# Summing gated expert outputs on TensorE in four pieces instead of adding halves on GpSimd first

## The chip, the cores and the metric

The kernel runs on one core of a Trainium2 chip. The time is the device time of one execution in microseconds (us), as the median of the runs. A profiled execution gives the trace from which the rows below are taken.

## The reference

A transformer block over x of 16 sequences, 512 tokens, 128 features, all in float32. Attention and a mixture-of-experts layer both read the same normalised x, and both are added to x:

```
x = L0_attn_x
xn = _layernorm(x, axis=-1)
x = x + _L0_attn_ref(xn, ...) + _L0_ffn_ref(xn, ...)
```

The attention has 16 heads of width 8 and blocks of 64 tokens; the first block's queries see all keys, the others their own block and its neighbours. The mixture of experts splits the 128 features of a token into 8 heads of 16, and routes each head's piece on its own to the best 2 of 16 experts (16 to 64, Gelu, back to 16):

```
h = x @ Wm + bm
t = h.reshape(bs * L_ * H, HD)
w = jax.nn.softmax(t @ expert_emb, axis=-1)
topw, topi = jax.lax.top_k(w, K)
hmid = jax.nn.gelu(jnp.einsum('td,edi->tei', t, W1) + b1, approximate=False)
eo = jnp.einsum('tei,eio->teo', hmid, W2) + b2
comb = (sel * topw[:, :, None]).sum(axis=1)
out = comb.reshape(bs, L_, d) @ Wo + bo
```

Here `sel` are the two chosen rows of `eo`. The kernel computes all 16 experts and multiplies by gates that are zero for the experts not chosen.

## The kernel before, in words

The work is done sequence by sequence ("batch" below, 16 of them), and each engine has its own program; they meet at counting semaphores. A batch has two phases, and the batches are interleaved: the Gelu phase of batch b+1 follows the softmax phase of batch b.

**The Gelu phase** has 16 steps (PAIRS). In each, TensorE computes two groups of hidden values into the two halves of `ring` (`hidden`, L940), attention scores in chunks for the row maxima (`score_chunks`, L920) and, three steps later, the second expert layer of an earlier pair (`second`, L953). ScalarE takes `ring` through Gelu (L567) into `arena`. VectorE takes the maxima (L699) and multiplies the second layer's output by its gates (`gate_half`, L731), which leaves `gated`: 16 tiles of 128 by 512, of which tile 2j and tile 2j+1 are the two units (expert halves) of head number j in the program's order. The rest of the previous batch's attention, its output projection, and the projections of the next batch lie between these.

**The softmax phase** has 8 pairs of slots, named (g, n) with g from 0 to 7 and n 0 or 1. In each slot TensorE computes shifted scores into half n of `ring` (`shifted`, L979: 20 matmuls for n = 0, 12 for n = 1), and ScalarE takes their exponential (L552: 1024 columns for n = 0, 768 for n = 1). The wait ahead of `shifted(g, n)` is for the exponential of (g-1, n), since it frees the half of `ring`. Ahead of (4, 0) there is one more wait, for a transfer that SyncE's queue issues (`m_in`, rows of the maxima into `q_st`). Behind the shifted scores of a slot stands at most one piece of other work, a filler, written out by hand in `softmax_phase`: the last pieces of `second`, parts of `combine` (L965), and the attention of heads 0 to 7 with their probabilities (`attend(0, ...)`, L995), key block by key block. Behind the last slot come the remaining key blocks, then `turn_gates` (L895), which transposes the next batch's gates that VectorE's routing chain has made (its last instruction is L672), and then the first `hidden` of the next Gelu phase.

**Combining.** `combine` sums, for each head, over the experts' partitions with a matrix of ones (`head_sum`) into `c_bank`. GpSimd first adds the two units of each head in place (`add_halves`, L473), so that `combine` has 8 tiles to read: two groups of four heads, each in two token halves of 256 columns, four matmuls a call. ScalarE copies the sum to `combT` (L556) between the exponentials of (7, 0) and (7, 1); the output projection reads it in the next phase. GpSimd also splits the projections t, q and k into bfloat16 parts (L443 to L446), and its additions lie around them. SyncE's queue issues the DMAs that restack these parts, in a fixed order.

Of the kernel before, what the change touches and what calls it, by code (L numbers as in the profile page):

```python
# [8 lines left out]
ALU = mybir.AluOpType  # L9
# [3 lines left out]
B, N, D = 16, 512, 128  # L13
# [6 lines left out]
FH, FD = 8, 16  # L20
# [17 lines left out]
PAIRS = GROUPS // 2  # L38
# [57 lines left out]
def place(use):  # L96

    if use in PLACE:
        return PLACE[use]
    kind, n = use  # L100
    return {"ch": (S, S), "sec": (U, G)}[kind][n % 2]
# [74 lines left out]
def program(nc, x, first, weights, rows, biases, w1b1, minus_d, zeros_d, ones_d, out):  # L176
    with ExitStack() as ctx:
# [6 lines left out]
        def sem(name):  # L184
            return ctx.enter_context(nc.semaphore(name))
# [7 lines left out]
        head_sum = weights_sb[:, 5 * D + NTILE * 32:].rearrange("p (k o) -> p k o", o=32)  # L193
# [17 lines left out]
        gated = sb("gated", [P, 2 * FH, N])  # L211
# [45 lines left out]
        s_bank, c_bank = chunks[:, 0, :], chunks[:, 1, :]  # L257
# [21 lines left out]
        g_full, g_free = sem("g_full"), sem("g_free")  # L279
# [2 lines left out]
        banks = (s_bank, c_bank, u_bank, g_bank)  # L282
        full, free = (s_full, c_full, u_full, g_full), (s_free, c_free, u_free, g_free)
        hid_ready, prob_ready = sem("hid_ready"), sem("prob_ready")
        halves_added = sem("halves_added")
        residual_ready, y_out = sem("residual_ready"), sem("y_out")
        dve_done, act_done, pool_done = sem("dve_done"), sem("act_done"), sem("pool_done")

# [137 lines left out]
        @block.gpsimd  # L426
        def _(pool):
            step, var_s, xr_s, t_in_s, q_in_s, k_in_s = (Count() for _ in range(6))
            uses = Uses()

            def link(ins):

                ins.then_inc(pool_done, 1)
                pool.wait_ge(pool_done, step.up())

            def power():
                pool.wait_ge(var_ready, var_s.up())
                nc.gpsimd.tensor_tensor(rstd[:, :], var_eps[:, :], minus_half[:, :], ALU.pow).then_inc(rstd_ready, 1)  # L438

            zeros = zero_col[:, :].broadcast_to([P, N])  # L440

            def split(src, parts, done):
                link(nc.gpsimd.tensor_tensor(parts[:, 0, :], src, zeros, ALU.add))  # L443
                link(nc.gpsimd.tensor_tensor(qk_tmp[:, :], src, parts[:, 0, :], ALU.subtract))
                link(nc.gpsimd.tensor_tensor(parts[:, 1, :], qk_tmp[:, :], zeros, ALU.add))
                ins = nc.gpsimd.tensor_tensor(parts[:, 2, :], qk_tmp[:, :], parts[:, 1, :], ALU.subtract)  # L446
                ins.then_inc(done, 1)
                pool.wait_ge(done, split_s[done.name].up())

            split_s = {done.name: Count() for done in (t_split, q_split, k_split)}  # L450

            def split_t():
                wait(pool, t_in, t_in_s.now)
                t_in_s.up(16 * NTERM)
                pool.wait_ge(u_free, uses.full("t"))
                split(t32[:, :], t_parts, t_split)

            def split_q():
                wait(pool, q_in, q_in_s.now)
                q_in_s.up(16 * NTERM)  # L460
                pool.wait_ge(g_free, uses.full("q"))
                split(q32[:, :], q_parts, q_split)

            def split_k():
                wait(pool, k_in, k_in_s.now)
                k_in_s.up(16 * NTERM)
                pool.wait_ge(u_free, uses.full("k"))
                split(k32[:, :], k_parts, k_split)

            def add_halves(j):  # L470

                pool.wait_ge(g_free, uses.full(("sec", 2 * j + 1)))
                nc.gpsimd.tensor_tensor(gated[:, 2 * j, :], gated[:, 2 * j, :], gated[:, 2 * j + 1, :],  # L473
                                        ALU.add).then_inc(halves_added, 1)

            def softmax_phase(more):
                uses.phase(uses_of_softmax(more))
                add_halves(FH - 2)
                add_halves(FH - 1)
                pool.wait_ge(xr_in, xr_s.up(16))  # L480
                for j in range(NT):
                    ins = nc.gpsimd.tensor_tensor(y[:, j, :], y[:, j, :], bo_sb[:, :], ALU.add)  # L482
                ins.then_inc(residual_ready, 1)

            def gelu_phase(with_out, early):
                uses.phase(uses_of_gelu(with_out, early))
                if early:
                    power()
                for j in range(FH - 2):
                    add_halves(j)  # L490
                    if early and j == 2:
                        split_t()
                    if early and j == 3:
                        split_q()
                    if early and j == 4:
                        split_k()

            def prologue():
                link(nc.gpsimd.memset(zero_col[:, :], 0.0))
                link(nc.gpsimd.memset(minus_half[:, :], -0.5))  # L500
                for p in range(2):
                    nc.gpsimd.memset(k_st[p][:, :, :].bitcast(U32), 0).then_inc(cleared, 1)
                power()
                pool.wait_ge(const_in, 16 * 2)
                nc.gpsimd.tensor_tensor(bo_sb[:, :], bo_two[:, 0:D], bo_two[:, D:2 * D], ALU.add).then_inc(made, 1)
                pool.wait_ge(made, N_MADE)
                uses.phase(USES_FIRST)
                t_in_s.up(16 * NTERM)
                split_s[t_split.name].up()
                split_q()  # L510
                split_k()
                gelu_phase(False, True)

            def body(b, p, more, more2, more3):
                softmax_phase(more)
                if more:
                    gelu_phase(True, more2)

            over_batches(prologue, body)

        @block.scalar
        def _(act):
            ring_s, hid_s = Count(), Count()
            uses = Uses()
# [19 lines left out]
            def softmax_phase(more):  # L544
                logits_free = uses.full("logits") if more else 0
                uses.phase(uses_of_softmax(more))
                for g in range(NG):
                    for n in range(2):
                        act.wait_ge(ring_full, ring_s.up())
                        at = n * UNIT_WIDTH[0]  # L550
                        src = ring[:, n, :, :].rearrange("p a n -> p (a n)")[:, 0:UNIT_WIDTH[n]]
                        nc.scalar.activation(prob_half[g // 4][:, g % 4, at:at + UNIT_WIDTH[n]], src,  # L552
                                             ACT.Exp).then_inc(prob_ready, 1)
                        if g == 7 and n == 0:
                            act.wait_ge(c_full, uses.full("comb"))
                            nc.scalar.activation(combT[:, :], c_bank[:, :], ACT.Identity).then_inc(c_free, 1)  # L556
                    if more and g == 2:
                        gate_exp(logits_free)
# [294 lines left out]
        def _(pe):  # L853
            mm = nc.tensor.matmul

            xn_s, gate_s, hid_s, prob_s, added_s, t_in_s, q_in_s, k_in_s, m_in_s, mx_s, clear_s = (Count() for _ in range(11))
            uses = Uses()

            def claim(use):
# [95 lines left out]
                if tok.stop == N:  # L955
                    ins.then_inc(full[at], 1)

            def combine(group, tok):

                if tok.start == 0:  # L960
                    if group == 0:
                        claim("comb")
                    pe.wait_ge(halves_added, added_s.up(FH // 2))
                for q in range(4):
                    ins = mm(c_bank[32 * q:32 * (q + 1), tok], head_sum[:, group, :], gated[:, 8 * group + 2 * q, tok],  # L965
                             start=(group == 0 and tok.start == 0), stop=(group == 1), skip_group_check=True)
                if group == 1 and tok.stop == N:
                    ins.then_inc(c_full, 1)

            def shifted(g, n, p):  # L970
# [65 lines left out]
            def softmax_phase(p, more):  # L1036
                uses.phase(uses_of_softmax(more))
                turn_max(1)
                for g in range(NG):
                    if g % 4 == 0:  # L1040
                        pe.wait_ge(m_in[g // 4], m_in_s.at(16 * 6))
                    for n in range(2):
# [13 lines left out]
                            second(PAIRS - 1, early_half)  # L1056
                        if (g, n) == (3, 0):
                            second(PAIRS - 1, late_half)
                        if (g, n) == (4, 1):
                            pe.wait_ge(prob_ready, prob_s.at(8))  # L1060
                            attend(0, [0, 1])
                        if (g, n) == (5, 0):
                            attend(0, [2])
                        if (g, n) == (5, 1):
                            combine(1, early_half)
                        if (g, n) == (6, 0):
                            attend(0, [3])
                        if (g, n) == (6, 1):
                            combine(1, late_half)
                        if (g, n) == (7, 0):  # L1070
                            attend(0, [4])
                        if (g, n) == (7, 1):
                            attend(0, [5, 6, 7])
                if more:
                    turn_gates()
                att0_free[0], comb_free[0] = uses.full("att0"), uses.full("comb")
# [150 lines left out]
```

## Time and profile before

| what | value |
|---|---|
| median of the runs | 1066.91 us (1066.91 to 1068.81, 3 runs) |
| the profiled execution's own time | 1066.35 us |
| its span, first to last instruction | 1064.2 us |
| TensorE busy | 993.2 us, 93% |
| VectorE busy | 862.2 us, 81% |
| ScalarE busy | 796.9 us, 75% |
| GpSimd busy | 430.6 us, 40% |
| mean granted TensorE clock | 0.987 |

The span is the stretch that the trace covers; 2.15 us of the profiled execution's own time lie outside it. Busy times are the union of an engine's instructions. On TensorE a matmul's end is modelled, and neighbouring matmuls overlap in the rows, so the start of the next group says more of what a group costs than its own duration. A row "x32" in a timeline counts instructions; a float32 matmul of the program shows as two.

### The profile page before, as it was taken

How to read it: one execution, taken by the hardware profiler on the slowest of the kernel's cores; microseconds unless marked ns; L12 is line 12 of the kernel's file. 1: busy time of each engine (PE TensorE's matmuls, PEld its weight loads, DVE VectorE, ACT ScalarE, POOL GpSimd, SP SyncE). 2: the span in 40 equal slices, each digit the busy share in tenths (PEclk: the TensorE clock that was granted, in tenths of full speed). 3: DMA queues.
4: the chain of work that ended last, by engine and by line, in shares of the span. 5: the costliest groups of instructions: out<-in, count | busy, mean ns of one | idle time of the engine just before them, and what ended most of it. 6: DMA issues, size and time to landing. Idle time of an engine off the chain costs nothing.

```text
span 1064.2 us, 44326 instructions
## 1 busy us (share of the span) xinstructions
PE 993.2 (93%) x19776; PEld 485.6 (46%) x19776; DVE 862.2 (81%) x1540; ACT 796.9 (75%) x882; POOL 430.6 (40%) x405
## 2 busy tenths in 40 slices
PE   2799999999999999999999999999999999999997
PEld 1345444454444545445454444545445454444534
DVE  8788788887888788788887888888788887888781
ACT  2488686877868678696877968778696877968784
POOL 5172451715326172441715326172351715326121
PEclk8699999999999999999999999999999999999999
DMA  4955658464684745658465684745657565674720
GB/s 101 166 103 121 128 103 161 70 144 97 116 167 78 148 92 120 136 103 160 71 132 109 111 172 70 154 96 119 134 103 141 90 134 107 111 164 71 152 55 22
DMA packets 114195, 123.21 MB, mean 116 GB/s; under 512 B 19059, under 2 KB 80883, under 8 KB 113892
## 3 DMA queue, kind: packets, MB, share of 16 engines
q1 hardware_dynamic: 114006, 120.38, 57.5%
q8 instruction: 156, 2.56, 1.0%
q14 instruction: 33, 0.27, 0.1%
HBM read 10.29 MB, written 4.19 MB: 14 GB/s over the span
## 4 chain that ended last, share of the span: by engine, by line
PE 63%; DVE 18%; ACT 14%; issue 3%; POOL 1%; DMA 0%; SPq 0%; ACTq 0%; DVEq 0%; POOLq 0%
PE ring L940 14%; ACT arena L552 10%; PE u_bank L953 7%; DVE part_max L699 6%; PE chunks L920 6%; PE g_bank L953 6%; PE u_bank L995 5%; DVE gated L731 4%; PE ring L979 4%; PE g_bank L995 4%; PE u_bank L876 3%; PE u_bank L1030 3%; DVE v_dg L689 2%; ACT L552 2%; PE chunks L965 2%
## 5 line engine op out<-in xcount | busy, mean ns | idle before, releaser
L567 ACT ACTIVATE arena<-ring 128x1024 f32<-128x1024 f32 x512 | 498.3, 1022 | 231.2 <-PE ring L940 231.2
L473 POOL TENSOR_TENSOR gated<-gated 128x512 f32<-128x512 f32 x128 | 174.9, 1366 | 429.0 <-DVE gated L731 426.7
L699 DVE TENSOR_REDUCE part_max<-chunks 128x16 f32<-128x1024 f32 (+1 forms) x256 | 278.6, 1088 | 63.1 <-PE chunks L920 62.3
L940 PE MATMUL ring<-t_st,w_st 99*32 99x512 bf16 x4096 | 278.1, 383 | 10.7 <-DMA t_st<-t_parts 10.5
L552 ACT ACTIVATE arena<-ring 128x1024 f32<-128x1024 f32 (+1 forms) x256 | 217.5, 929 | 4.3 <-PE ring L979 0.5
L940 PEld LDWEIGHTS ring<-t_st,w_st 99*32 99x32 bf16 x4096 | 115.0, 96 | 197.7 <-issue 104.5
L953 PE MATMUL g_bank<-arena,weights 128*32 128x512 f32 (+1 forms) x1152 | 138.7, 553 | 0.0
L953 PE MATMUL u_bank<-arena,weights 128*32 128x512 f32 x1024 | 137.0, 601 | 0.0
L979 PE MATMUL ring<-q_st,k_st 64*64 64x64 bf16 (+2 forms) x4096 | 106.7, 217 | 19.3 <-ACT arena L552 16.2
L731 DVE SCALAR_TENSOR_TENSOR gated<-g_bank,first,gated 128x512 f32<-128x512 f32 x128 | 95.8, 748 | 27.4 <-PE g_bank L953 24.9
L731 DVE SCALAR_TENSOR_TENSOR gated<-u_bank,first,gated 128x512 f32<-128x512 f32 x128 | 95.8, 749 | 26.3 <-PE u_bank L953 24.2
L979 PEld LDWEIGHTS ring<-q_st,k_st 64*64 64x64 bf16 x4096 | 69.4, 106 | 104.2 <-ACT arena L552 71.7
L920 PE MATMUL chunks<-k_st,q_st 64*64 64x192 bf16 (+1 forms) x2560 | 99.9, 249 | 8.6 <-DVE part_max L699 6.6
L920 PEld LDWEIGHTS chunks<-k_st,q_st 64*64 64x64 bf16 x2560 | 47.9, 106 | 117.3 <-issue 88.8
L482 POOL TENSOR_TENSOR y<-y,bo 128x128 f32<-128x128 f32 x64 | 27.3, 458 | 96.3 <-DMA y<-in_x 96.3
L995 PE MATMUL u_bank<-arena,v_dg 128*32 128x64 f32 (+3 forms) x1664 | 65.4, 285 | 0.0
L995 PE MATMUL g_bank<-arena,v_dg 128*32 128x64 f32 (+3 forms) x1664 | 57.9, 282 | 0.1
L680 DVE COPY gates<-chunks 128x512 f32<-128x512 f32 x32 | 20.7, 686 | 33.7 <-PE chunks L895 33.7
L995 PEld LDWEIGHTS g_bank<-arena,v_dg 128*32 128x32 f32 x1664 | 37.4, 110 | 14.4 <-issue 2.5
L438 POOL TENSOR_TENSOR rstd<-var_eps,minus_half 128x4 f32<-128x4 f32 x16 | 16.3, 1019 | 67.8 <-DVE var_eps L619 67.8
L965 PE MATMUL chunks<-gated,weights 128*32 128x256 f32 x512 | 40.9, 391 | 0.0
L953 PEld LDWEIGHTS u_bank<-arena,weights 128*32 128x32 f32 x1024 | 26.1, 109 | 29.3 <-issue 26.4
(115 smaller groups left out, 1139.0 us busy)
## 6 DMA issues: line engine op xcount, KB each, us to landing
gated<-gates SPq DMA_DIRECT2D x256, 256.0 KB, 5.4
t_st<-t_parts SPq DMA_DIRECT2D x96, 128.0 KB, 4.5
q_st<-q_parts SPq DMA_DIRECT2D x96, 128.0 KB
k_st<-k_parts SPq DMA_DIRECT2D x96, 128.0 KB, 2.9
xt<-in_x SPq DMA_DIRECT2D x16, 256.0 KB, 5.0
y<-in_x SPq DMA_DIRECT2D x16, 256.0 KB, 3.9
out<-y SPq DMA_DIRECT2D x16, 256.0 KB, 5.6
q_st<-m_parts SPq DMA_DIRECT2D x192, 4.0 KB, 1.8
```

What stands on the lines that cost most here:

```text
L473: nc.gpsimd.tensor_tensor(gated[:, 2 * j, :], gated[:, 2 * j, :], gated[:, 2 * j + 1, :], ALU.add).then_inc(halves_added, 1)
L552: nc.scalar.activation(prob_half[g // 4][:, g % 4, at:at + UNIT_WIDTH[n]], src, ACT.Exp).then_inc(prob_ready, 1)
L567: nc.scalar.activation(hid[:, gi % G_RING, :, :], ring[:, gi % 2, :, :], ACT.Gelu).then_inc(hid_ready, 1)
L699: nc.vector.tensor_reduce(part_max[:, g % 4, to:to + 2 * n].rearrange("p (a n) -> p a n", a=2), src, AX.X, ALU.max).then_inc(s_free, 1)
L731: nc.vector.scalar_tensor_tensor(gated[:, n, :], banks[at][:, :], b2col[:, n % 2:n % 2 + 1], gated[:, n, :], ALU.add, ALU.mult).then_inc(f ...
L876: ins = mm(banks[at][cols, :], weight[:, cols], xnT[:, :], start=True, stop=True)
L920: ins = mm((s_bank, c_bank)[crossed][HALF * half:HALF * (half + 1), col:col + width], q_st[p][rows, g, qb * BZ:(qb + 1) * BZ], k_st[p][row ...
L940: ins = mm(ring[32 * q:32 * (q + 1), gi % 2, a, :], w1_st[:, t * P + 32 * q:t * P + 32 * (q + 1)], t_st[p][:, h, :], start=True, stop=True)
L953: ins = mm(banks[at][32 * a:32 * (a + 1), tok], w2_sb[:, t, :], hid[:, slot, a % 2, tok], start=True, stop=True)
L965: ins = mm(c_bank[32 * q:32 * (q + 1), tok], head_sum[:, group, :], gated[:, 8 * group + 2 * q, tok], start=(group == 0 and tok.start == 0 ...
L979: ins = mm(ring[HALF * half:HALF * (half + 1), n, bank, c0:c0 + width], k_st[p][rows, g, m * BZ:(m + 1) * BZ], q_st[p][rows, g, lo:lo + wi ...
L995: ins = mm(banks[at][32 * q:32 * (q + 1), lo:lo + width], v_dg[:, V_ORDER.index(m), 4 * grp + q, :], prob_half[grp][:, q, col + off:col + ...
```

## The change

GpSimd's `add_halves` goes, with its semaphore. `combine` takes a piece number instead of a group: pieces 0 and 1 are the two units of the first four heads, pieces 2 and 3 those of the other four, and all are accumulated in the same bank. So there are 8 calls a batch where there were 4. They stand in other slots of the softmax phase, two key blocks of `attend` move behind the last slot, and ScalarE's copy of the sum moves behind its last exponential.

```
-            def add_halves(j):
-                pool.wait_ge(g_free, uses.full(("sec", 2 * j + 1)))
-                nc.gpsimd.tensor_tensor(gated[:, 2 * j, :], gated[:, 2 * j, :], gated[:, 2 * j + 1, :],
-                                        ALU.add).then_inc(halves_added, 1)
...
-                        if g == 7 and n == 0:
+                        if g == 7 and n == 1:
                             act.wait_ge(c_full, uses.full("comb"))
                             nc.scalar.activation(combT[:, :], c_bank[:, :], ACT.Identity).then_inc(c_free, 1)
...
-            def combine(group, tok):
+            def combine(piece, tok):
+                group, unit = divmod(piece, 2)
                 if tok.start == 0:
-                    if group == 0:
+                    if piece == 0:
                         claim("comb")
-                    pe.wait_ge(halves_added, added_s.up(FH // 2))
+                    if group == 1:
+                        pe.wait_ge(free[place(("sec", PAIRS - 2 + unit))], uses.full(("sec", PAIRS - 2 + unit)))
                 for q in range(4):
-                    ins = mm(c_bank[32 * q:32 * (q + 1), tok], head_sum[:, group, :], gated[:, 8 * group + 2 * q, tok],
-                             start=(group == 0 and tok.start == 0), stop=(group == 1), skip_group_check=True)
-                if group == 1 and tok.stop == N:
+                    ins = mm(c_bank[32 * q:32 * (q + 1), tok], head_sum[:, group, :],
+                             gated[:, 8 * group + 2 * q + unit, tok],
+                             start=(piece == 0 and tok.start == 0), stop=(piece == 3), skip_group_check=True)
+                if piece == 3 and tok.stop == N:
                     ins.then_inc(c_full, 1)
...
+                        if (g, n) == (3, 1):
+                            combine(1, early_half)
+                        if (g, n) == (4, 0):
+                            combine(1, late_half)
                         if (g, n) == (4, 1):
                             pe.wait_ge(prob_ready, prob_s.at(8))
                             attend(0, [0, 1])
                         if (g, n) == (5, 0):
                             attend(0, [2])
                         if (g, n) == (5, 1):
-                            combine(1, early_half)
+                            combine(2, early_half)
                         if (g, n) == (6, 0):
-                            attend(0, [3])
+                            combine(2, late_half)
                         if (g, n) == (6, 1):
-                            combine(1, late_half)
+                            combine(3, early_half)
                         if (g, n) == (7, 0):
-                            attend(0, [4])
+                            combine(3, late_half)
                         if (g, n) == (7, 1):
-                            attend(0, [5, 6, 7])
+                            attend(0, [3, 4, 5, 6, 7])
```

TensorE's program around slot (4, 0), before. The L979 rows are shifted scores: the first row ends those of (3, 1), the next seven are those of (4, 0) and (4, 1), and L995 is attention.

```order
L979 MATMUL ring<-q_st,k_st 64x192 x2
L979 MATMUL ring<-q_st,k_st 64x128 x8
L979 MATMUL ring<-q_st,k_st 64x64 x8
L979 MATMUL ring<-q_st,k_st 64x128 x4
L979 MATMUL ring<-q_st,k_st 64x64 x4
L979 MATMUL ring<-q_st,k_st 64x192 x4
L979 MATMUL ring<-q_st,k_st 64x64 x2
L979 MATMUL ring<-q_st,k_st 64x192 x2
L995 MATMUL u_bank<-arena,v_dg 32x128 x4
L995 MATMUL u_bank<-arena,v_dg 32x192 x4
```

The same place now, where the line of the shifted scores is L968, that of `combine` L953, and that of attention L984.

```order
L968 MATMUL ring<-q_st,k_st 64x192 x2
L953 MATMUL chunks<-gated,weights 32x256 x4
L968 MATMUL ring<-q_st,k_st 64x128 x8
L968 MATMUL ring<-q_st,k_st 64x64 x8
L968 MATMUL ring<-q_st,k_st 64x128 x4
L953 MATMUL chunks<-gated,weights 32x256 x4
L968 MATMUL ring<-q_st,k_st 64x64 x4
L968 MATMUL ring<-q_st,k_st 64x192 x4
L968 MATMUL ring<-q_st,k_st 64x64 x2
L968 MATMUL ring<-q_st,k_st 64x192 x2
L984 MATMUL u_bank<-arena,v_dg 32x128 x4
L984 MATMUL u_bank<-arena,v_dg 32x192 x4
```

The two slots (3, 1) and (4, 0), which had no filler, now hold a `combine` call each.

TensorE's program from the end of slot (7, 1) on, before: attention of key blocks 5, 6 and 7, then the gates' transposes and the first hidden values.

```order
L979 MATMUL ring<-q_st,k_st 64x192 x2
L995 MATMUL u_bank<-arena,v_dg 32x64 x4
L995 MATMUL u_bank<-arena,v_dg 32x192 x4
L995 MATMUL u_bank<-arena,v_dg 32x64 x4
L995 MATMUL u_bank<-arena,v_dg 32x192 x4
L995 MATMUL u_bank<-arena,v_dg 32x64 x4
L995 MATMUL u_bank<-arena,v_dg 32x128 x4
L895 MATMUL chunks<-first,gate_two 128x128 x8
L940 MATMUL ring<-t_st,w_st 32x512 x8
```

And now (L881 are the gates' transposes).

```order
L968 MATMUL ring<-q_st,k_st 64x192 x2
L984 MATMUL u_bank<-arena,v_dg 32x64 x4
L984 MATMUL u_bank<-arena,v_dg 32x192 x4
L984 MATMUL u_bank<-arena,v_dg 32x64 x4
L984 MATMUL u_bank<-arena,v_dg 32x192 x4
L984 MATMUL u_bank<-arena,v_dg 32x64 x4
L984 MATMUL u_bank<-arena,v_dg 32x192 x4
L984 MATMUL u_bank<-arena,v_dg 32x64 x4
L984 MATMUL u_bank<-arena,v_dg 32x192 x4
L984 MATMUL u_bank<-arena,v_dg 32x64 x4
L984 MATMUL u_bank<-arena,v_dg 32x128 x4
L881 MATMUL chunks<-first,gate_two 128x128 x8
```

Four groups of attention matmuls, those of key blocks 3 and 4, have come in ahead of the gates' transposes; their former slots (6, 0) and (7, 0) hold `combine` calls.

## Rows read from the trace of the kernel before

**Rows 1.** The page: busy time by engine, and the chain that ended last
```profile
PE 993.2 (93%) x19776; PEld 485.6 (46%) x19776; DVE 862.2 (81%) x1540; ACT 796.9 (75%) x882; POOL 430.6 (40%) x405
...
PE 63%; DVE 18%; ACT 14%; issue 3%; POOL 1%; DMA 0%; SPq 0%; ACTq 0%; DVEq 0%; POOLq 0%
```

**Rows 2.** Ninth batch of the chain in order of time: start us, us, what
```profile
597.11 1.63 ACT arena L552 x2
...
599.20 0.68 PE u_bank L995 x16
599.88 0.35 PE ring L979 x20
600.23 0.57 PE u_bank L995 x8
...
601.15 0.57 PE chunks L965 x8
...
604.83 1.34 PE u_bank L995 x48
```

**Rows 3.** TensorE timeline, ninth batch: start us, us, engine, line, [idle before <-releaser]
```profile
597.09 0.42 PE L979 MATMUL ring<-q_st,k_st 64*64 64x64 bf16 x12
598.17 0.42 PE L979 MATMUL ring<-q_st,k_st 64*64 64x128 bf16 x20 [0.66 <-ACT arena L552]
598.78 0.42 PE L979 MATMUL ring<-q_st,k_st 64*64 64x64 bf16 x12 [0.19 <-ACT arena L552]
...
604.42 0.42 PE L979 MATMUL ring<-q_st,k_st 64*64 64x64 bf16 x12
604.76 1.41 PE L995 MATMUL u_bank<-arena,v_dg 128*32 128x64 f32 x48
606.11 1.09 PE L895 MATMUL chunks<-first,gate_two 128*128 128x128 f32 x8
607.13 0.61 PE L940 MATMUL ring<-t_st,w_st 99*32 99x512 bf16 x8
```

**Rows 4.** ScalarE's timeline, end of the same phase
```profile
604.89 0.59 ACT L556 ACTIVATE combT<-chunks 128x512 f32<-128x512 f32 x1
...
606.20 1.28 ACT L567 ACT_TABLE_LOAD   x1
607.79 1.03 ACT L567 ACTIVATE arena<-ring 128x1024 f32<-128x1024 f32 x1 [0.31 <-PE ring L940]
```

**Rows 5.** VectorE's timeline, end of the same phase
```profile
603.47 1.22 DVE L672 TENSOR_TENSOR gate_two<-z,top 128x1024 f32<-128x1024 f32 x1
```

**Rows 6.** Groups by line and shape: xcount | busy us, mean ns | idle before
```profile
L473 POOL TENSOR_TENSOR gated<-gated 128x512 f32<-128x512 f32 x128 | 174.9, 1366 | 429.0 <-DVE gated L731 426.7
...
L965 PE MATMUL chunks<-gated,weights 128*32 128x256 f32 x512 | 40.9, 391 | 0.0
```

**Rows 7.** GpSimd and SyncE timelines, end of the next Gelu phase
```profile
645.99 1.16 POOL L446 TENSOR_TENSOR q_parts<-qk_tmp,q_parts 128x512 bf16<-128x512 f32 x1
...
652.31 1.91 SPq L321 DMA_DIRECT2D q_st<-q_parts  x3
```

**Rows 8.** Who TensorE waited for: us in total, times, longest us
```profile
PE chunks L920 <- DVE part_max L699: 6.6, 16, 1.3
...
PE ring L979 <- DMA q_st<-m_parts: 1.8, 3, 0.7
```

**Rows 9.** TensorE's timeline, attention of the other heads, next phase
```profile
611.71 1.08 PE L995 MATMUL g_bank<-arena,v_dg 128*32 128x64 f32 x32
612.61 1.05 PE L940 MATMUL ring<-t_st,w_st 99*32 99x512 bf16 x16
```

**Rows 10.** TensorE's timeline, slot (4, 0) of the last batch
```profile
1040.94 0.92 PE L979 MATMUL ring<-q_st,k_st 64*64 64x128 bf16 x32 [0.41 <-DMA q_st<-m_parts]
```

**Rows 11.** One line's instructions: duration ns min/median/max
```profile
L652 DVE TENSOR_TENSOR gates<-gate_two,top x32: 691/930/946, 20.9 to 983.4; 128x512 f32<-128x512 f32 x32
```

**Rows 12.** A Gelu phase: length, busy PE, PEld, DVE, ACT, POOL, clock, DMA
```profile
607.20:653.30 46.10, 44.86 (x798) 21.02 (x798) 38.52 (x73) 32.16 (x36) 21.34 (x21) 1.00 0.60 119
```

More of the change, by code:

```diff
@@ L284, in program @@
         hid_ready, prob_ready = sem("hid_ready"), sem("prob_ready")
-        halves_added = sem("halves_added")
         residual_ready, y_out = sem("residual_ready"), sem("y_out")
@@ L468, in split_k @@
                 split(k32[:, :], k_parts, k_split)
-            def add_halves(j):
-                pool.wait_ge(g_free, uses.full(("sec", 2 * j + 1)))
-                nc.gpsimd.tensor_tensor(gated[:, 2 * j, :], gated[:, 2 * j, :], gated[:, 2 * j + 1, :],
-                                        ALU.add).then_inc(halves_added, 1)
             def softmax_phase(more):
                 uses.phase(uses_of_softmax(more))
-                add_halves(FH - 2)
-                add_halves(FH - 1)
                 pool.wait_ge(xr_in, xr_s.up(16))
@@ L488, in gelu_phase @@
                     power()
[L489 to L496, printed above, removed]
+                    split_t()
+                    split_q()
+                    split_k()
             def prologue():
@@ L854, in _ @@
             mm = nc.tensor.matmul
-            xn_s, gate_s, hid_s, prob_s, added_s, t_in_s, q_in_s, k_in_s, m_in_s, mx_s, clear_s = (Count() for _ in range(11))
+            xn_s, gate_s, hid_s, prob_s, t_in_s, q_in_s, k_in_s, m_in_s, mx_s, clear_s = (Count() for _ in range(10))
             uses = Uses()
```

## The prediction

> **What bounds the kernel now.** I read the page first. TensorE is busy 93% of the span and holds 63% of the chain that ended last [rows 1], so an edit that adds TensorE work is free only where TensorE stands waiting. Next comes the chain in order of time through the softmax phase of the ninth batch [rows 2]; the other batches show the same picture, but for a few where a transfer was late. Up to 598.74 the chain is ScalarE's: two exponentials take 1.63 us. From slot (4, 1) on it is TensorE's and stays there: shifted scores 0.35, filler 0.57, again and again, so a pair of slots with two fillers takes 2 x (0.35 + 0.57) = 1.84 us, longer than ScalarE's 1.63. A filler of two attention blocks took 0.68, and the three blocks behind the last slot 1.34. The phase thus has two regimes: a place around (4, 0) where TensorE waits for exponentials, and everything behind it, where TensorE sets the pace. The timeline shows how large the hole is [rows 3]: (3, 1) starts at 597.09 and needs 0.35, (4, 0) starts only at 598.17 after 0.66 idle, (4, 1) at 598.78 after another 0.19. (A wait counted from the modelled end of a matmul comes out shorter than one counted from the 0.35 that a slot takes in the chain; I count by starts.) Behind the last slot the three attention blocks run from 604.76 to 606.11, the gates' transposes to 607.13, and then the first hidden values.
>
> Who else could hold the end of the phase? ScalarE has its copy of the sum, the last exponential and the table load behind it until 606.20 + 1.28 = 607.48, and then waits 0.31 for TensorE's hidden values [rows 4]. VectorE's routing chain ends with L672 at 603.47 + 1.22 = 604.69 [rows 5], 1.42 us before TensorE comes to the transposes that wait for it. Both are ahead of TensorE.
>
> **The change, part by part.**
>
> GpSimd's additions: 128 of 1366 ns, 174.9 us of GpSimd time [rows 6]. GpSimd is busy 40% and spends most of the time around them waiting for VectorE. What it does next, the splits of t, q and k, comes earlier, but nobody takes that up: the q split of the shown phase ended at 645.99 + 1.16 = 647.15, while SyncE's queue came to its restacking only at 652.31 [rows 7], since its DMAs stand in a fixed order. So an earlier split starts no transfer earlier, and this part is worth 0. If SyncE's order were not in the way it would still feed only the next softmax phase, in whose wait list transfers have 1.8 us in all [rows 8]. That is its upper bound as a gain.
>
> The new `combine` calls: four more a batch, each 4 matmuls of 256 columns. One as a filler costs 0.57 from the end of a slot to the next [rows 2].
> - In (3, 1): 597.09 + 0.35 + 0.57 = 598.01, still before 598.17, where the exponential of (3, 0) lets (4, 0) go. Cost 0. If that cover were gone it would be 0.57.
> - In (4, 0): 598.17 + 0.35 + 0.57 = 599.09, where (4, 1) started at 598.78. Cost 0.31. ScalarE cannot take that back, since from here on TensorE's 1.84 a pair exceeds its 1.63, so the whole train behind starts 0.31 later. The gap that the call fills there is 0.61 - 0.35 = 0.26. Bounds: 0.45 - 0.26 = 0.19, if the call costs what the same number of columns costs behind the last slot (below), and 0.64 - 0.19 = 0.45, by the duration that such a filler's row shows and the idle time that (4, 1) shows [rows 3].
> - In (6, 0) and (7, 0): a `combine` call takes the place of an attention block. Both are 0.57 in such a slot. Cost 0 there.
>
> The attention of key blocks 3 and 4 behind the last slot: the same 256 columns a block, next to others of its kind. The blocks 4 and 5 of the other heads ran from 611.71 to 612.61, 0.90 for two [rows 9], and three blocks, one of them smaller, took 1.34 [rows 2], 0.45 each. Two blocks of 0.45 would be 0.90; part of the 0.90 is entering from work of another kind, which the tail already pays, so I take 0.87. Bounds: 0.80, and 2 x 0.57 = 1.14, if they cost what they did as fillers. TensorE goes straight on to the transposes, so all of it is on the path.
>
> ScalarE's copy of the sum, 0.59 [rows 4], behind the last exponential: that exponential comes earlier against its scores, and copy and table load end about 0.3 later than before, while the hidden values for Gelu come 1.2 later. Its reader, the output projection, is half a phase away, and the transposes into the same bank come over a microsecond behind it. 0.
>
> Waits: `combine` no longer waits for GpSimd. The two new waits, for VectorE's release of the last two gated tiles, stand at (5, 1) and (6, 1), while the matmuls that feed those tiles end behind (3, 0), several slots before; all of TensorE would be queued behind these waits, but they are met by then.
>
> The Gelu phase starts from TensorE's end of the softmax phase for ScalarE and VectorE alike, so the delay goes through it unchanged.
>
> Sum for an ordinary batch: 0.31 + 0.87 = 1.18 us, times 15 = 17.7. In the last batch (4, 0) was held only 0.41 by a transfer [rows 10], so the two early pieces cost up to 2 x 0.57 - 0.41 = 0.73; I take 0.5, with the tail 1.4. Together 19.1 us on the profiled execution's own 1066.35 us (its span of 1064.2 and the 2.15 around it): 1085.4. The median of the runs is 0.56 higher, 1086.0 by that. I take 1085.7.
>
> **A rule against the row.** VectorE's L652 takes 930 ns at the median and 691 at the least [rows 11]; it runs twice a batch beside GpSimd's additions, so the additions seem to hold it up by 0.24 us. The Trainium skill's page "SBUF — State Buffer" says that a VectorE instruction with two SBUF inputs and a GpSimd instruction that reads SBUF exclude each other for a whole instruction (section "SBUF: two separate sides"). By that rule the change frees VectorE; the trace agrees in direction, at 0.24 us rather than a whole instruction. If all of it were on the path it would give back 2 x 0.24 x 15 = 7.2 us and the sum would be 1078.5. By the rows it gives nothing, since that chain ends 1.42 us before anyone waits for it.
>
> **The rivals.**
> - *The routing chain held the end of the phase, and the change is faster.* The place is the wait of the gates' transposes for L672. If it decided there, TensorE's extra 1.18 would be free and the freed VectorE would give 0.48 a batch: 1066.9 - 7.2 = 1059.7. It decides only if the chain ended 1.42 us later than the rows show; against it stands the trace in every batch.
> - *The Gelu phase takes the delay up, no change.* In its 46.10 us TensorE is busy 44.86 [rows 12], idle 1.24, above all in waits for VectorE's maxima, 6.6 us in the whole trace [rows 8]. If these came from arrears of VectorE out of the softmax phase, the later start would fill them: 15 x 1.24 = 18.6 of the 19.1 would come back, 1067 by the median. Against it: VectorE idles just ahead of that phase, waiting for TensorE, so it has no arrears to work off.
> - *Nothing hides.* All four calls cost 0.57 on the path, 2.28 a batch, 36.5 us: 1103.4; the busy time of today's 64 calls, 40.9 [rows 6], as a second price gives 1107.8. Needs TensorE not to wait at (4, 0); the 0.66 says it does.
> - *The tail costs filler prices.* 0.31 + 1.14 = 1.45 a batch, 23.2 + 0.2: 1090.3.
> - *The late transfer.* The maxima land close ahead of (4, 0), and three times TensorE waited for them, 0.7 at the longest [rows 8]. With the hole filled such a wait moves nothing new, but its frequency may change: 0.5 us a batch, 4 batches, +2: 1087.7.
>
> **How the numbers follow.** The forecast 0.76 (1083.5 to 1087), the filler-priced tail 0.07, the late transfer 0.06, nothing hides 0.04, Gelu phase takes it up 0.04, the routing chain 0.03. For the range: the first three and part of the partial ones, 1083 to 1090, with 0.11 outside for the distant rivals and a little for sizes that miss: about 0.8 inside. Within 0.2% (2.1 us) is what a measurement can tell from no change. Slower 0.93, same 0.04, faster 0.03.
>
> **What the profile of the changed kernel would show.** (4, 0) 1.08 us behind (3, 1) as before, (4, 1) some 0.31 later with no idle time ahead of it, attention behind the last slot 2.2 us long instead of 1.34, the stretch between the same points of two batches 65.1 instead of 63.9, 16 x 8 `combine` calls, L652's like at 0.69. Wrong would be: idle time on TensorE in slots (5, 0) to (7, 1), which would mean ScalarE sets the pace after all; a transposes' wait for VectorE; or waits for VectorE in the Gelu phase that are shorter than before.

## The result, and the profile after

The changed kernel takes 1091.24 us at the median (1090.90 to 1091.78, 4 runs) against 1066.96 for the kernel before: slower by a factor of 1.0223, with a 95% interval of 1.0210 to 1.0236, or 24.3 us. The prediction said slower, 1085.7 us, 1083 to 1090. The direction and the two costs on TensorE that it named were right; the time lies 1.2 us above the range. One term is missing from its sum: what GpSimd's moved instructions do to VectorE in the Gelu phase.

The page of the changed kernel, its span and the same lines as [rows 1]:

```profile
span 1089.4 us, 45176 instructions
...
PE 1025.6 (94%) x20288; PEld 499.7 (46%) x20288; DVE 857.8 (79%) x1540; ACT 798.2 (73%) x882; POOL 256.8 (24%) x277
...
PE 70%; DVE 19%; ACT 6%; issue 3%; POOL 1%; DMA 1%; SPq 1%; DVEq 0%; POOLq 0%
```

TensorE's share of the ending chain has gone from 63% to 70%, that of ScalarE from 14% to 6%. Around slot (4, 0) the chain now runs through TensorE, since the call nearly fills its idle time there. ScalarE still releases the slot: the exponential that it waits for ends 0.15 us ahead of it in both traces.

**The softmax phase went as worked out.** TensorE's timeline of the ninth batch (start us, us, engine, line, tiles; L968 are the shifted scores, L953 `combine`, L984 attention), to be read beside [rows 3]:

```profile
610.76 0.42 PE L968 MATMUL ring<-q_st,k_st 64*64 64x64 bf16 x12
611.11 0.64 PE L953 MATMUL chunks<-gated,weights 128*32 128x256 f32 x8
611.84 0.42 PE L968 MATMUL ring<-q_st,k_st 64*64 64x128 bf16 x20
612.20 0.64 PE L953 MATMUL chunks<-gated,weights 128*32 128x256 f32 x8
612.76 0.42 PE L968 MATMUL ring<-q_st,k_st 64*64 64x64 bf16 x12
613.11 0.75 PE L984 MATMUL u_bank<-arena,v_dg 128*32 128x128 f32 x16
613.79 0.42 PE L968 MATMUL ring<-q_st,k_st 64*64 64x128 bf16 x20
...
618.39 0.42 PE L968 MATMUL ring<-q_st,k_st 64*64 64x64 bf16 x12
618.74 2.29 PE L984 MATMUL u_bank<-arena,v_dg 128*32 128x64 f32 x80
620.95 1.10 PE L881 MATMUL chunks<-first,gate_two 128*128 128x128 f32 x8
621.98 0.61 PE L926 MATMUL ring<-t_st,w_st 99*32 99x512 bf16 x8
```

The `combine` call at 611.11 stands in the old hole, and (4, 0) at 611.84 comes 1.08 us after (3, 1) at 610.76, exactly as before: that call is free. From (4, 0) to (4, 1) it is now 612.76 - 611.84 = 0.92 us, where it was 0.61: 0.31 as predicted. The attention behind the last slot runs from 618.74 to 620.95, 2.21 against 1.35: 0.86 more, predicted 0.87. From the phase's first shifted scores to the gates' transposes it is 17.28 us against 16.12.

ScalarE's side, as [rows 4]: its wait for TensorE's hidden values has grown from 0.31 to 1.19 us, so it was not near the path.

```profile
620.18 1.28 ACT L553 ACT_TABLE_LOAD   x1
622.65 1.03 ACT L553 ACTIVATE arena<-ring 128x1024 f32<-128x1024 f32 x1 [1.19 <-PE ring L926]
```

**What is missing lies in the Gelu phase.** The first shifted scores of the ninth and the tenth batch, before, and then after:

```profile
589.99 0.80 PE L979 MATMUL ring<-q_st,k_st 64*64 64x128 bf16 x32
...
653.89 0.80 PE L979 MATMUL ring<-q_st,k_st 64*64 64x128 bf16 x32
```

```profile
603.67 0.80 PE L968 MATMUL ring<-q_st,k_st 64*64 64x128 bf16 x32
...
669.01 0.80 PE L968 MATMUL ring<-q_st,k_st 64*64 64x128 bf16 x32
```

653.89 - 589.99 = 63.90 us a batch before, 669.01 - 603.67 = 65.34 after: 1.44 more, of which the softmax phase has 1.17. Counted from the gates' transposes on, every TensorE group of the Gelu phase starts within 0.04 us of where it did before, up to the logits (L885 before, L871 now), which start 0.27 later, as does everything behind them. The logits are the router's scores, from which the gates of the next batch are made. They wait for a bank that VectorE has to release with its second `gated` multiplication of the stretch. Ahead of that, VectorE splits the row maxima into bfloat16 parts, once for each half of a batch; below, "the split" is the last instruction of this, for the first half. Here are that split, the two multiplications behind it, the GpSimd instruction that ran when the split began, and the logits, before (VectorE L722, L731; GpSimd L443):

```profile
643.20 0.49 DVE L722 TENSOR_TENSOR m_parts<-m_tmp,m_parts 32x128 bf16<-32x128 f32 x1
643.73 0.75 DVE L731 SCALAR_TENSOR_TENSOR gated<-u_bank,first,gated 128x512 f32<-128x512 f32 x1
...
645.53 0.74 DVE L731 SCALAR_TENSOR_TENSOR gated<-g_bank,first,gated 128x512 f32<-128x512 f32 x1
...
642.51 1.04 POOL L443 TENSOR_TENSOR q_parts<-q,zero_col 128x512 bf16<-128x512 f32 x1
...
646.41 1.08 PE L885 MATMUL g_bank<-first,t 128*32 128x128 f32 x32
```

And after (VectorE L708, L717; GpSimd L445):

```profile
658.06 0.76 DVE L708 TENSOR_TENSOR m_parts<-m_tmp,m_parts 32x128 bf16<-32x128 f32 x1
658.85 0.75 DVE L717 SCALAR_TENSOR_TENSOR gated<-u_bank,first,gated 128x512 f32<-128x512 f32 x1
...
660.65 0.74 DVE L717 SCALAR_TENSOR_TENSOR gated<-g_bank,first,gated 128x512 f32<-128x512 f32 x1
...
657.51 1.16 POOL L445 TENSOR_TENSOR q_parts<-qk_tmp,q_parts 128x512 bf16<-128x512 f32 x1
...
661.53 1.08 PE L871 MATMUL g_bank<-first,t 128*32 128x128 f32 x32 [0.39 <-DVE gated L717]
```

The split, two SBUF inputs of 32 by 128, takes 0.49 us before and 0.76 after. In both it ends a moment behind the GpSimd instruction: 642.51 + 1.04 = 643.55 and 643.20 + 0.49 = 643.69, 0.14 apart; 657.51 + 1.16 = 658.67 and 658.06 + 0.76 = 658.82, 0.15 apart. It looks as if the split waited until GpSimd's instruction is over; the experiments below test that. Counted from the gates' transposes, GpSimd's q split starts at 33.1 us where it started at 36.4, and it is its last instruction now, met earlier in its course, that stands in the way.

The logits start 0.14 us behind the end of the second multiplication in both traces: 645.53 + 0.74 = 646.27 and 646.41 before, 660.65 + 0.74 = 661.39 and 661.53 after. So VectorE set their start in the kernel before too, although only the row of after shows a wait (0.39), since before TensorE's other work lasted until then. The chain in order of time of the kernel before says the same. It runs through VectorE's split and the instructions behind it, and comes back to TensorE at the logits:

```profile
643.20 0.50 DVE m_parts L722
...
643.73 0.75 DVE gated L731
644.48 1.13 DVE part_max L699
645.61 0.67 DVE gated L731
...
646.41 1.08 PE g_bank L885 x32
```

The prediction read this chain in the softmax phase only ([rows 2]).

Where the additions themselves had been in the way (L652, [rows 11]; the same line is L638 now) the hold is gone, 691 ns at the median where it was 930, and that buys nothing, as foreseen:

```profile
L638 DVE TENSOR_TENSOR gates<-gate_two,top x32: 691/691/695, 21.0 to 1005.4; 128x512 f32<-128x512 f32 x32
```

The profiled execution is 25.2 us longer than that of before. 15 x 1.17 + 1.08 for the softmax phases and 15 x 0.27 for the maxima give 22.7. Another 1.4 us (with one 0.27 of these in it) lie ahead of the first softmax phase: the granted clock stood at 0.5 of full speed for 23.9 us in both traces, but rose 46.4 us into the span instead of 44.2. In three batches in the middle stand single stalls of 0.4 to 0.75 us, one for a late transfer and two inside a group of shifted scores, without anything that the profile names:

```profile
477.12 0.33 PE L968 MATMUL ring<-q_st,k_st 64*64 64x64 bf16 x10
477.72 0.27 PE L968 MATMUL ring<-q_st,k_st 64*64 64x192 bf16 x2 [0.26 <-issue]
```

The trace of before has one late transfer, 0.47 us, and one batch in which the split of the maxima took 0.83. The rest is in the output projection of the last batch, where the clock fell 8.7 us ahead of the end instead of 6.3.

### The profile page after: what moved, and what is told of

Same layout as the page of the kernel before. It is cut to its first block, busy times and chain, and to the rows that moved or that the text cites. A ratio compares the mean times of both kernels' runs of the same rounds, so it can differ in the third digit from the quotient of the medians.

```text
span 1089.4 us, 45176 instructions
## 1 busy us (share of the span) xinstructions
PE 1025.6 (94%) x20288; PEld 499.7 (46%) x20288; DVE 857.8 (79%) x1540; ACT 798.2 (73%) x882; POOL 256.8 (24%) x277
## 4 chain that ended last, share of the span: by engine, by line
PE 70%; DVE 19%; ACT 6%; issue 3%; POOL 1%; DMA 1%; SPq 1%; DVEq 0%; POOLq 0%
PE ring L926 14%; PE u_bank L939 7%; PE g_bank L939 7%; PE ring L968 7%; PE chunks L953 7%; DVE part_max L685 6%; PE chunks L906 6%; PE u_bank L984 5%; DVE gated L717 4%; PE g_bank L984 4%; PE u_bank L1019 3%; PE u_bank L862 3%; ACT arena L538 2%; DVE v_dg L675 2%; ACT L538 2%
## 5 line engine op out<-in xcount | busy, mean ns | idle before, releaser
L968 PEld LDWEIGHTS ring<-q_st,k_st 64*64 64x64 bf16 x4096 | 69.6, 106 | 105.9 <-ACT arena L538 60.1
L717 DVE SCALAR_TENSOR_TENSOR gated<-g_bank,first,gated 128x512 f32<-128x512 f32 x128 | 95.8, 748 | 28.1 <-PE g_bank L939 25.6
L717 DVE SCALAR_TENSOR_TENSOR gated<-u_bank,first,gated 128x512 f32<-128x512 f32 x128 | 95.8, 749 | 26.7 <-PE u_bank L939 24.7
L968 PE MATMUL ring<-q_st,k_st 64*64 64x64 bf16 (+2 forms) x4096 | 107.3, 217 | 7.9 <-ACT arena L538 4.4
L442 POOL TENSOR_TENSOR t_parts<-t,zero_col 128x512 bf16<-128x512 f32 x15 | 15.6, 1039 | 314.6 <-DVE t L615 314.6
L953 PE MATMUL chunks<-gated,weights 128*32 128x256 f32 x1024 | 81.8, 391 | 0.0
L984 PE MATMUL u_bank<-arena,v_dg 128*32 128x64 f32 (+3 forms) x1664 | 58.8, 283 | 0.0
L984 PE MATMUL g_bank<-arena,v_dg 128*32 128x64 f32 (+3 forms) x1664 | 57.9, 282 | 0.0
L984 PEld LDWEIGHTS g_bank<-arena,v_dg 128*32 128x32 f32 x1664 | 37.5, 110 | 14.0 <-issue 2.5
L984 PEld LDWEIGHTS u_bank<-arena,v_dg 128*32 128x32 f32 x1664 | 36.6, 109 | 8.2
L939 PEld LDWEIGHTS g_bank<-arena,weights 128*32 128x32 f32 x1152 | 27.0, 108 | 27.3 <-issue 18.0
```

The lines of the kernel that those rows point to most:

```text
L717: nc.vector.scalar_tensor_tensor(gated[:, n, :], banks[at][:, :], b2col[:, n % 2:n % 2 + 1], gated[:, n, :], ALU.add, ALU.mult).then_inc(f ...
L939: ins = mm(banks[at][32 * a:32 * (a + 1), tok], w2_sb[:, t, :], hid[:, slot, a % 2, tok], start=True, stop=True)
L968: ins = mm(ring[HALF * half:HALF * (half + 1), n, bank, c0:c0 + width], k_st[p][rows, g, m * BZ:(m + 1) * BZ], q_st[p][rows, g, lo:lo + wi ...
L984: ins = mm(banks[at][32 * q:32 * (q + 1), lo:lo + width], v_dg[:, V_ORDER.index(m), 4 * grp + q, :], prob_half[grp][:, q, col + off:col + ...
```

## The experiments

The kernel before ran beside them on the same chip: 1067.09 us at the median of 17 runs for the first four, 1067.16 of 13 for the others, with a spread of 1064.7 to 1070.5. An ordinary batch (first shifted scores to first shifted scores) repeats within 0.03 us in a trace, so this length is given with each and is the sharper measure.

**GpSimd kept busy at the old places.**

```
+            def spare_add(j):
+                pool.wait_ge(g_free, uses.full(("sec", 2 * j + 1)))
+                link(nc.gpsimd.tensor_tensor(qk_tmp[:, :], qk_tmp[:, :], qk_tmp[:, :], ALU.add))
...
+                for j in range(FH - 2):
+                    spare_add(j)
+                    if early and j == 2:
+                        split_t()
+                    if early and j == 3:
+                        split_q()
+                    if early and j == 4:
+                        split_k()
```

> The changed kernel, with GpSimd kept as busy as before: at the places of the old additions it adds a scratch tile to itself (128x512, the same waits), and the splits of t, q and k stand between them as before. TensorE's program is that of the changed kernel. Theory A (without the additions the q split runs some 3.6 us earlier against VectorE and its last instruction now stands in front of VectorE's last split of the row maxima, which takes 0.76 us instead of 0.49 and delays the logits on TensorE by 0.27 a batch): that instruction is back near 0.49 and 15 x 0.27 = 4.0 us come back, 1087.2. Rival (the 0.27 has to do with TensorE's own new order, or VectorE is slower for another reason): 1091.2 as the changed kernel.

1084.71 us (1.0167 of before, 1.0150 to 1.0183), the batch 64.95. Adding work to GpSimd makes the changed kernel 6.5 us faster. VectorE's split takes 0.37:

```profile
655.35 0.37 DVE L721 TENSOR_TENSOR m_parts<-m_tmp,m_parts 32x128 bf16<-32x128 f32 x1
...
654.54 1.04 POOL L442 TENSOR_TENSOR q_parts<-q,zero_col 128x512 bf16<-128x512 f32 x1
```

The scratch addition reads one tile twice and takes 1.04 instead of 1.28, and the q split stands 0.12 earlier against VectorE's split than in the kernel before (0.81 ahead of it instead of 0.69). Its first instruction ends at 655.58, and VectorE's ends at 655.72, again 0.14 later. The gain of 0.39 in the batch is the 0.76 - 0.37 of that one instruction; it exceeds the 0.27 expected since the place met was not quite the old one, and so the total lies below the 1087.2 expected.

**The q split behind the split of the maxima.**

```
                     split_t()
+                    pool.wait_ge(m_split, m_s.at(1))
                     split_q()
                     split_k()
+                m_s.up(2)
```

> The changed kernel, with one wait more on GpSimd: the q split starts only when VectorE's split of the first half's row maxima is done, so that no GpSimd instruction runs beside that split. Theory A: the instruction takes 0.28 us as in the other half, at least the 0.27 a batch comes back and at most 0.27 + 0.22, by the slack that TensorE had ahead of the logits before: 1083.9 to 1087.2. Rival (a collision of the two engines costs nothing on TensorE): 1091.2, or later if the delayed q split holds up its transfers.

1083.22 us (1.0142, 1.0124 to 1.0159), the batch 64.86. The instruction takes 0.28 as its twin in the other half does, and 0.48 a batch comes back, the upper end of what was expected; the total lies 0.7 us below the range given:

```profile
652.47 0.28 DVE L710 TENSOR_TENSOR m_parts<-m_tmp,m_parts 32x128 bf16<-32x128 f32 x1
...
652.88 1.04 POOL L442 TENSOR_TENSOR q_parts<-q,zero_col 128x512 bf16<-128x512 f32 x1 [4.50 <-DVE m_parts L710]
```

**A small instruction ahead of the q split.**

```
                     split_t()
+                    link(nc.gpsimd.tensor_tensor(qk_tmp[:, 0:64], qk_tmp[:, 0:64], qk_tmp[:, 0:64], ALU.add))
                     split_q()
```

> The changed kernel with a small GpSimd instruction (128x64, about 0.3 us) between the t split and the q split, which moves the q split that much later. Theory A in its strict form (VectorE's instruction waits until the GpSimd instruction that runs has ended): the instruction of VectorE, 0.76 now, grows by the length of the added one to about 1.05, another 0.3 a batch, 1095.5. Rival (the two share the port and both go slower while they overlap): it stays near 0.76 or gets shorter, 1091 or less.

1096.58 us (1.0279, 1.0263 to 1.0295), the batch 65.71. The added instruction takes 0.29 us and, with the gap behind it, puts the q split 0.37 us later. VectorE's instruction takes 1.12 us:

```profile
659.67 1.12 DVE L710 TENSOR_TENSOR m_parts<-m_tmp,m_parts 32x128 bf16<-32x128 f32 x1
...
659.49 1.16 POOL L445 TENSOR_TENSOR q_parts<-qk_tmp,q_parts 128x512 bf16<-128x512 f32 x1
...
663.52 1.08 PE L873 MATMUL g_bank<-first,t 128*32 128x128 f32 x32 [0.39 <-DVE gated L719]
```

It begins at 659.67 and ends at 660.79; GpSimd's ends at 660.65, 0.14 earlier. The two overlap for almost a microsecond and GpSimd's keeps its 1.16, so here nothing is shared. The instruction added to GpSimd costs TensorE 0.37 a batch. This rules out the rival that both go slower while they overlap.

Over the four variants of the changed kernel the split took 0.28, 0.37, 0.76 and 1.12 us, and the batch 64.86, 64.95, 65.34 and 65.71: the same differences to 0.01. The kernel before stands in the same row. Its split of 0.49 puts the logits 40.31 us behind the gates' transposes; in the four variants they start 40.10, 40.19, 40.57 and 40.95 us behind them (medians of 15 batches). So no part of the split's time is covered by other work, before or after.

**The same wait in the kernel before.**

```
                     if early and j == 3:
+                        pool.wait_ge(m_split, m_s.at(1))
                         split_q()
```

> The kernel before with the same wait on GpSimd, q split behind the split of the row maxima. Theory A: that instruction goes from 0.49 to 0.28, and up to 0.21 x 15 = 3.2 us come off, 1063.7 to 1066.9, so this would be faster than both kernels. Rival (the 0.49 of before was covered by TensorE's work): no change, 1066.9. If the later q split delays the additions behind it up to the second group's combine: over 1067.

1070.62 us over 12 runs (1064.84 to 1075.23), 1.0030 of before, 1.0012 to 1.0048: slower, although the ordinary batch is 63.69 instead of 63.90, as expected. So the expectation missed. The profiled execution, at 1066.49 one of the shorter ones, shows a second collision. Everything on GpSimd stands later, so its addition for head number 5 now meets the split of the second maxima, in all 15 batches at 1.04 to 1.07 us where it took 0.28:

```profile
653.93 1.06 DVE L724 TENSOR_TENSOR m_parts<-m_tmp,m_parts 32x128 bf16<-32x128 f32 x1
...
653.56 1.28 POOL L473 TENSOR_TENSOR gated<-gated 128x512 f32<-128x512 f32 x1
```

That split feeds the transfer ahead of slot (4, 0), and TensorE's waits for it are up from 1.8 us [rows 8] to 6.5 in this execution. That this makes the median longer is tested by the next run.

```profile
PE ring L981 <- DMA q_st<-m_parts: 6.5, 6, 1.7
```

**Both splits of the maxima kept clear.**

```
             def add_halves(j):
+                if j == FH - 3:
+                    pool.wait_ge(m_split, m_s.at(2))
                 pool.wait_ge(g_free, uses.full(("sec", 2 * j + 1)))
```

> The kernel before with the q split behind VectorE's split of the first maxima, and now also GpSimd's addition for head number 5 behind the split of the second maxima, which in the kernel with the first wait alone took 1.01 to 1.07 us instead of 0.28 and made the transfer ahead of slot (4, 0) later. Theory A (GpSimd holds up whichever of the two splits it overlaps): both splits at 0.28, the ordinary batch 63.69 instead of 63.90, and no more late transfers than in the kernel before: 1063.9, faster than both kernels. Rival (the slower runs of the first wait came from something else): 1067 to 1071 again.

1064.26 us over 8 runs (1062.05 to 1065.50), 0.9967 of before, 0.9955 to 0.9979: faster than both kernels, by 2.9 us of the medians. The batch is 63.69, both splits are at 0.28, and GpSimd's addition starts behind the second one:

```profile
653.42 0.28 DVE L726 TENSOR_TENSOR m_parts<-m_tmp,m_parts 32x128 bf16<-32x128 f32 x1
...
653.83 3.07 POOL L475 TENSOR_TENSOR gated<-gated 128x512 f32<-128x512 f32 x2 [0.86 <-POOL k_parts L446]
```

The late transfers are gone with it:

```profile
PE ring L983 <- DMA q_st<-m_parts: 0.8, 1, 0.8
```

**Without the calls in (3, 1) and (4, 0).**

```
-                        if (g, n) == (3, 1):
-                            combine(1, early_half)
-                        if (g, n) == (4, 0):
-                            combine(1, late_half)
```

> The changed kernel without the two combine calls in slots (3, 1) and (4, 0): the second unit of the first four heads is left out of the sum. Theory A (the call in (3, 1) is free, the one in (4, 0) costs 0.31): an ordinary batch gets 0.31 shorter, the last one 0.5, together 5.1 us, 1086.1 against 1091.2. Rival (both calls are on the path at 0.57): 18.2 us off, 1073.

1084.76 us (1.0166, 1.0152 to 1.0179), the batch 65.03: 0.31 less than 65.34, to the hundredth. The total fell by 6.5, 1.4 more than the sum of the batches says, which is within the spread of such totals.

**Without attention blocks 3 and 4.**

```
-                            attend(0, [3, 4, 5, 6, 7])
+                            attend(0, [5, 6, 7])
```

> The changed kernel without the attention of key blocks 3 and 4 of the first eight heads, which stood behind the last slot (that part of the output is left out). Theory A (they cost 0.87 there, next to others of their kind): 16 x 0.87 = 13.9 us off, 1077.3. Rival (filler prices, 0.57 each): 18.2 off, 1073.0. If the tail were not on the path: 1091.2.

1076.23 us (1.0087, 1.0073 to 1.0101), the batch 64.47: 0.87 less than 65.34. The filler price is ruled out, though the rival that used it had the number nearest to the measured one, 1090.3.

**Half of the change.**

```
+                        if (g, n) == (3, 1):
+                            combine(1, 0, early_half)
+                        if (g, n) == (4, 0):
+                            combine(1, 0, late_half)
...
                         if (g, n) == (5, 1):
-                            combine(1, early_half)
+                            combine(1, 1, early_half)
                         if (g, n) == (6, 0):
                             attend(0, [3])
                         if (g, n) == (6, 1):
-                            combine(1, late_half)
+                            combine(1, 1, late_half)
```

> Half of the change: the first four heads are added on GpSimd as before, the other four are summed by TensorE in two pieces, the first of them in (3, 1) and (4, 0), the second in (5, 1) and (6, 1); attention blocks 3 and 4 stay in their slots. Theory A: only the 0.31 of (4, 0) is left on TensorE, and the additions ahead of the q split keep VectorE's split of the maxima at 0.49: 15 x 0.31 + 0.5 = 5.2 on 1067.0, 1072.2. Rival (it is the tensor work as such that counts, two calls more at 0.57): 1085.

1073.27 us (1.0054, 1.0042 to 1.0066), the batch 64.21: 0.31 more than 63.90. 64 additions and 768 matmul records, where it was 128 and 512 [rows 6]:

```profile
L473 POOL TENSOR_TENSOR gated<-gated 128x512 f32<-128x512 f32 x64 | 81.9, 1280 | 316.9 <-DVE gated L730 316.9
...
L966 PE MATMUL chunks<-gated,weights 128*32 128x256 f32 x768 | 61.3, 391 | 0.0
```

## Why the prediction was wrong

- *What bounds the kernel*: right for the softmax phase, and read there alone. There TensorE waits at (4, 0), sets the pace behind it, and no wait of TensorE's moved into slots (5, 0) to (7, 1).
- *The calls in (3, 1) and (4, 0)*, 0 and 0.31: right; 0.31 in the timeline, and 0.31 when they are left out.
- *The attention moved behind the last slot*, 0.87: right; 0.86 in the timeline, 0.87 when it is left out. The last batch alone was put 0.3 too high: 1.4, measured 1.08, since TensorE had stood a little before the other heads' attention there, and the tail cost 0.63 instead of 0.87.
- *ScalarE's copy and the new waits of `combine`*, 0: right; no wait of TensorE's appeared there.
- *GpSimd's additions, "this part is worth 0"*: this step failed. It asked who takes up the splits' results earlier, and found nobody, which was right. It did not ask what the splits run beside once they stand 3.3 us earlier. They then hold up VectorE's split of the maxima by 0.27 more, and the kernel's time depended on that instruction already. The part costs 0.27 a batch, 15 x 0.27 = 4.05 us. With it the sum is 1085.7 + 4.05 = 1089.8, inside the range that was given; the measured 1091.24 is 1.4 us above that, and 1.8 with the last batch put right. The cause of that remainder stays open: the one trace shows where such time lies (the start, the stalls, the end), not why.
- *The rule against the row*: the Trainium skill's page "SBUF — State Buffer" (section "SBUF: two separate sides") says that of a VectorE instruction with two SBUF inputs and a GpSimd instruction that reads SBUF, the later one blocks until the other has ended. The traces agree: the split's end stands 0.14 to 0.15 us behind GpSimd's in all 15 batches of each trace with a collision, wherever GpSimd's instruction was met. The prediction took L652's 0.24 for less than the rule says, and weighed the rule only for the instructions taken away. The rows of before show what the 0.24 is:

```profile
592.59 0.68 DVE L655 SCALAR_TENSOR_TENSOR gate_two<-z,rows 128x512 f32<-128x512 f32 x1
592.75 1.65 POOL L473 TENSOR_TENSOR gated<-gated 128x512 f32<-128x512 f32 x1 [2.19 <-DVE gated L731]
...
594.02 0.93 DVE L652 TENSOR_TENSOR gates<-gate_two,top 128x512 f32<-128x512 f32 x1
```

GpSimd's addition starts 0.16 us behind VectorE's L655, also with two SBUF inputs, and takes 1.65 where it otherwise takes 1.28. L652 meets only the last 0.38 us of it (592.75 + 1.65 = 594.40), and waits 0.24, 0.14 less. The split in the changed kernel met 658.67 - 658.06 = 0.61 of GpSimd's instruction and waited 0.76 - 0.28 = 0.48, 0.13 less. So L652 behaves like the split, and its 0.24 is short because little of the addition was left.
- *"The Gelu phase starts from TensorE's end ... so the delay goes through it unchanged"*: true to 0.04 us for its first 40 us, and false behind them, since GpSimd's place in it had changed.
- Of the rivals, none came true. That the filler-priced tail with 1090.3 lies nearest to the measured time is chance. The rival of the Gelu phase put its idle 1.24 us "above all" on the waits for the maxima, but 6.6 us in 16 batches are 0.4 a batch. The largest error was of a kind that no rival named.

## What to carry to other kernels

Work taken off an idle engine moves everything behind it on that engine, and if its instructions can hold up those of a busier one, the moved instructions have to be laid beside that engine's timeline just like new ones; here a GpSimd that was busy 40% of the time held up a 32 by 128 instruction of VectorE, and through it TensorE. A short instruction of VectorE at the head of a chain can be shielded with one wait on GpSimd, if what then moves later is followed in the same way: the first such wait cost more than it gave, the second made both pay. It pays to follow the chain in order of time through a whole batch, and not only through the phase that is edited: the chain of before already named the instruction that got slower. And an extra call is free only in the slot where the engine waits; a second one beside it was not.

## What the runs showed of the hardware that was not expected

A VectorE tensor_tensor of 32 by 128 with two SBUF inputs takes 0.28 us alone and up to 1.14 beside a GpSimd tensor_tensor of 128 by 512 of 1.16 us, which started first and is not lengthened; its end follows GpSimd's by 0.14 to 0.15 us in every such case of the traces. L652, of 128 by 512, ends 0.55 us behind GpSimd's addition in all 30 cases of the kernel before where it meets one. The wait shows as a longer duration of VectorE's instruction, not as idle time. VectorE's multiplications with one input in PSUM kept their 0.75 beside the same instructions. The granted clock rose from 0.5 of full speed to full between 42.5 and 47.1 us into the span over the ten traces, though TensorE's program up to there is the same in all, and the first softmax phase started between 77.6 and 79.6 us.
